# Transformer layer on one core: 48-row loads of the score operands, two tiles of expert work placed after the attention, tile-by-tile last statistics

## What was changed

Loads: each of the six products now has its own place in DRAM, so a side's pieces are stored by three transfers of two pieces for each partition instead of one of three, and each half of a side is loaded by one transfer of 48 rows instead of three of 16. The k side's places change so that strides fit.

Tiles 10 and 11 (steps H10 E10 H11 E11) and the last statistics of group 2 (Z2 V2 F2) leave the attention's plan. In the tail, E10 stands ahead of O3 (group 3's output projection) and E11 between A3 (its turned rows) and P3 (its mha matmuls); O3's constant matmuls go from 9 to 4, P3's two go.

Half sums: DVE, which added the halves of group 3's four tiles, does so for the last two; POOL takes the others. The statistics of a group's normalisation (LN2) wait tile by tile, not for the group's last tile.

```diff
-PLACES = (1, 2, 0)
-Q_PAIRS = (1, 0, 1)
-K_PAIRS = (1, 1, 0)
-PAIR_ROWS = 2 * HD
+PLACES = ((1, 2, 0), (0, 2, 1))
+PRODUCTS = 6
+BOTH_ROWS = PRODUCTS * HD
...
-LAST_TILES = 2 * T - GT
+LAST_TILES = 2 * T - GT // 2
...
-    14: "Z1@0 L2@1 S2@5 R2@5 K2@7 B2@8 H8@10 E8@12", 15: "H9@1 E9@3 H10@4 E10@6 H11@7 E11@9 Z2@12",
+    14: "Z1@0 L2@1 S2@5 R2@5 K2@7 B2@8 H8@10 E8@12", 15: "H9@1 E9@3",
...
-              "E8 E9 E10 E11 Z2 V2 F2")
+              "E8 E9")
...
-        "pe": "O3 A3 P3 C3 L3 R3 K3 B3 E12 E13 E14 E15",
-        "act": "A3 C3 L3 K3 E12 E13 E14 E15",
-        "dve": "O3 X3 P3 M3 L3 R3 K3 B3 E12 E13 E14 E15 Z3 F3",
-        "pool": "X3 P3 C3 B3 E12 E13 E14 E15 Z3",
+        "pe": "E10 O3 A3 E11 P3 C3 L3 R3 K3 B3 E12 E13 E14 E15",
+        "act": "E10 A3 E11 C3 L3 K3 E12 E13 E14 E15",
+        "dve": "O3 X3 E10 P3 E11 M3 Z2 L3 R3 K3 B3 E12 E13 E14 E15 Z3 F3",
+        "pool": "X3 E10 P3 E11 C3 Z2 V2 F2 B3 E12 E13 E14 E15 Z3",
...
-IDLE_WORK = {"C0": (12, 0), "O3": (0, 9), "A3": (0, 3), "P3": (0, 2), "C3": (0, 26), "L3": (0, 4), "R3": (0, 7),
+IDLE_WORK = {"C0": (12, 0), "O3": (0, 4), "A3": (0, 3), "C3": (0, 26), "L3": (0, 4), "R3": (0, 7),
              "K3": (0, 2), "B3": (0, 1)}
...
-        piece = [[v[:, at, :] for at in PLACES] for v in piece_all]
+        piece = [[v[:, at, :] for at in PLACES[1 - w % 2]] for w, v in enumerate(piece_all)]
...
-        piece_dram = nc.dram_tensor("piece_dram", [2, G, PIECES, HD, 2, PAIRS, GW], BF16).ap()
+        piece_dram = nc.dram_tensor("piece_dram", [2, G, PRODUCTS, HD, 2, PAIRS, GW], BF16).ap()
...
-        PACK_DMAS, SHIFT_DMAS = 2 * (len(Q_PAIRS) + len(K_PAIRS)), 2
-        STORE_DMAS = 1
+        PACK_DMAS, SHIFT_DMAS = 4, 2
+        STORE_DMAS = 3
...
                 for half in range(2):
-                    for i, first in enumerate(K_PAIRS if side else Q_PAIRS):
-                        at = HALF * half + PAIR_ROWS * i
-                        src = piece_dram[side, c, first:first + 2, :, half, from_pairs, :]
-                        sp.dma_start(packed[at:at + PAIR_ROWS, c, side, pairs, :],
-                                     src.rearrange("b d p n -> (b d) p n")).then_inc(done, 16)
+                    at = HALF * half
+                    src = piece_dram[side, c, :, :, half, from_pairs, :]
+                    sp.dma_start(packed[at:at + BOTH_ROWS, c, side, pairs, :],
+                                 src.rearrange("b d p n -> (b d) p n")).then_inc(done, 16)
...
                     dst = piece_dram[side, g].rearrange("b d two p n -> (d two p) b n")
-                    sp.dma_start(dst, piece_all[w]).then_inc(piece_out[w % 4], 16)
+                    high_mid = piece_all[w][:, 1:3, :] if side == 0 else piece_all[w][:, 0:3:2, :]
+                    high_low = piece_all[w][:, 0:2, :]
+                    for k in range(2):
+                        part = dst[:, 2 * k:2 * k + 2] if side else dst[:, k:4:2]
+                        sp.dma_start(part, high_mid).then_inc(piece_out[w % 4], 16)
+                    sp.dma_start(dst[:, 4:6], high_low).then_inc(piece_out[w % 4], 16)
...
                 for t in range(GT * g, GT * (g + 1)):
+                    if kind == LN2:
+                        dve.wait_ge(z_ready, T * n + t + 1)
                     ins = dve.bn_stats(stats[:, t, :], src[:, t, :])
...
             def out_stats(n, g):
-                dve.wait_ge(z_ready, T * n + GT * (g + 1))
                 ln_stats_of(LN2, n, g, y)
...
-                        keep_busy(IDLE_WORK[f"{step}{g}"][n], 0 if n else 3)
+                        keep_busy(IDLE_WORK[f"{step}{g}"][n], 4 if n else 3)
```

More of the change, by code:

```diff
@@ L48 @@
 PAIRS = H // 2
-SHIFT_ROW = len(Q_PAIRS) * PAIR_ROWS
+SHIFT_ROW = BOTH_ROWS
 MASK_ROW = SHIFT_ROW + 3
@@ L542, in scale_rows, with close @@
                 pool.tensor_tensor(y[:, group(g), :], y[:, group(g), :], rows_of(g1_rep[:]), ALU.mult).then_inc(y1_rows, 1)
+            def close(g):
+                pool.wait_ge(normed[LN2], EARLY + g + 1)
+                pool.tensor_tensor(y[:, group(g), :], y[:, group(g), :], rows_of(lnb[:, 0, :]), ALU.mult).then_inc(z_part, 1)
+                pool.wait_ge(z_part, G + g + 1)
+                pool.wait_ge(xb_ready, G + g + 1)
+                pool.tensor_tensor(x_tm[:, group(g), :], y[:, group(g), :], xb[1][:, group(g), :],
+                                   ALU.add).then_inc(x_new[2], 1)
             pool.memset(neg_half[:], -0.5).then_inc(prep_pool, 1)
@@ L554, in feed_forward @@
                         ln_rsqrt(LN2, n, g)
+                    elif step == "V":
+                        normalise(LN2, n, g)
                     elif step == "F" and n == 0:
                         ln_rsqrt(ATTN, n, g)
+                    elif step == "F":
+                        close(g)
                     elif step == "D":
```

## The computation

```
x = x + 0.5 * ffn(layernorm(x))
x = x + attn(layernorm(x))
x = x + 0.5 * ffn(layernorm(x))

ffn:  y1 = ln(x + mha(x)) * g1 + b1        # its sequence axis has length 1: mha is one 128x128 matrix
      y2 = ln(y1 + moe(y1)) * g2 + b2      # moe: argmax expert of 8, at most 256 rows each, gate * (h@w1+b1)@w2+b2
attn: scores = rope(q) @ rope(k).T / sqrt(8), rows see only pages (32 rows) up to their own
      out = softmax(scores) @ v @ wo
```

## Where the time went without the edit

| what | before |
|---|---|
| time, 3 runs | 428.95 us median (425.74 to 429.05) |
| profiled execution, its own time | 425.33 us |
| its span | 423.5 us |
| mean granted TensorE clock | 0.981 |
| busy: PE / ACT / DVE / POOL | 92% / 77% / 46% / 30% of the span |
| chain that ended last | PE 55%, ACT 13%, DVE 11%, issue 10%, DMA 4%, POOL 4%, SPq 2% |
| 200 to 250 us (attention): PE / ACT busy | 49.71 / 48.09 of 50.00 us |
| exponentials (L711) | 272, 253.7 us busy |
| copy of group 3's turned rows on ScalarE (L627), mean | 596 ns |
| DMA moved | 21.39 MB, HBM written 4.26 MB |

### Its profile

The page is one execution under the profiler, slowest core; times in us unless marked ns, Lnnn a source line. Parts: engine busy times, 40 slices in busy tenths (PEclk is TensorE's granted clock), DMA queues, the critical chain, the costliest instruction groups (busy, mean ns, idle before and its releaser), DMA issues.

```text
span 423.5 us, 7575 instructions
## 1 busy us (share of the span) xinstructions
PE 389.9 (92%) x2718; PEld 130.9 (31%) x2718; DVE 195.4 (46%) x739; ACT 324.3 (77%) x458; POOL 127.8 (30%) x201
## 2 busy tenths in 40 slices
PE   7889989789969699999999999999999999999990
PEld 3577433234422133222222222222222222113540
DVE  4865688799942333314242232262241322335455
ACT  1245457476689799999999999999999999984131
POOL 1472778663210022100302210062122511126413
PEclk9999999999969999999999999999999999999997
DMA  6890900000997199900000000000000000000000
GB/s 141 282 348 19 135 2 2 0 1 32 171 168 89 44 157 174 127 5 2 0 2 2 0 2 2 0 2 27 0 2 0 2 27 0 2 2 0 27 0 25
DMA packets 14941, 21.39 MB, mean 51 GB/s; under 512 B 2872, under 2 KB 11768, under 8 KB 13816
## 3 DMA queue, kind: packets, MB, share of 16 engines
q1 hardware_dynamic: 14612, 20.76, 23.8%
q0 software_dynamic: 288, 0.10, 0.1%
HBM read 16.60 MB, written 4.26 MB: 49 GB/s over the span
## 4 chain that ended last, share of the span: by engine, by line
PE 55%; ACT 13%; DVE 11%; issue 10%; DMA 4%; POOL 4%; SPq 2%; ACTq 0%; DVEq 0%; POOLq 0%
PE ps L1330 22%; PE ps L1308 13%; ACT arena L711 11%; PE ps L1139 9%; PE ps L1077 2%; DVE stats L736 2%; DMA packed<-piece_dram 2%; DVE arena L826 2%; PE ps L1093 1%; PE ps L1187 1%; PE ps L1113 1%; SPq L413 1%; PE ps L1145 1%; DMA x_tm<-in_x 1%; PE ps L1135 1%
## 5 line engine op out<-in xcount | busy, mean ns | idle before, releaser
L711 ACT ACTIVATE arena<-ps 128x1024 f32<-128x1024 f32 x272 | 253.7, 1066 | 12.9 <-PE ps L1308 12.0
L1330 PE MATMUL ps<-arena,v_st 128*9 128x512 f32 (+3 forms) x1280 | 144.4, 533 | 0.0
L1308 PE MATMUL ps<-packed 51*128 51x512 bf16 (+4 forms) x640 | 93.6, 355 | 9.4 <-issue 3.2
L498 POOL TENSOR_TENSOR rstd<-var_eps,neg_half 128x4 f32<-128x4 f32 x28 | 28.5, 1016 | 133.3 <-DVE var_eps L744 133.3
L1308 PEld LDWEIGHTS ps<-packed 51*128 51x128 bf16 (+1 forms) x640 | 23.3, 94 | 112.0 <-ACT arena L711 95.9
L517 POOL TENSOR_TENSOR arena<-trio 128x256 f32<-128x256 f32 x12 | 8.7, 726 | 96.4 <-DVE trio L826 96.4
L1330 PEld LDWEIGHTS ps<-arena,v_st 128*9 128x9 f32 x1280 | 20.6, 88 | 53.0 <-issue 37.5
L826 DVE SCALAR_TENSOR_TENSOR trio<-ps,arena,trio 128x128 f32<-128x128 f32 x64 | 18.0, 344 | 39.1 <-PE ps L1139 37.2
L1139 PE MATMUL ps<-w,arena 128*128 128x512 f32 x64 | 31.6, 620 | 4.7 <-DVE arena L826 4.7
L1139 PE MATMUL ps<-w,trio 128*128 128x512 f32 x64 | 34.1, 633 | 0.0
L662 ACT ACTIVATE arena<-ps,arena 128x128 f32<-128x128 f32 x64 | 17.9, 367 | 12.8 <-PE ps L1139 7.6
(11 more groups left out here) (146 smaller groups left out, 403.4 us busy)
## 6 DMA issues: line engine op xcount, KB each, us to landing
packed<-piece_dram SPq DMA_DIRECT2D x48, 128.0 KB, 6.2
piece_dram<-packed SPq DMA_DIRECT2D x6, 384.0 KB, 4.1
packed<-in_w1T SPq DMA_DIRECT2D x8, 256.0 KB, 5.0
packed<-in_w SPq DMA_DIRECT2D x8, 256.0 KB, 5.4
trio<-in_rope SPq DMA_DIRECT2D x2, 1024.0 KB, 6.8
packed<-in_template SPq DMA_DIRECT2D x2, 720.0 KB, 12.5
x_tm<-in_x SPq DMA_DIRECT2D x4, 256.0 KB, 5.6
out_rows<-x_tm SPq DMA_DIRECT2D x4, 256.0 KB, 2.3
```

What stands on the lines that cost most here:

```text
L498: pool.tensor_tensor(rstd[:, t], var_eps[:, t], neg_half[:], ALU.pow).then_inc(ln_rstd[kind], 1)
L711: nc.scalar.activation(pexp[:, n % PB, :], ps[:, at:at + 2, :].rearrange("p b n -> p (b n)"), ACT.Exp, scale=SCALE).then_inc(run.exp_done, 1)
L1308: ins = pe.matmul(ps[:, 2 * (n % SLOTS) + b, col:col + w], tile_of(rows, 1, pair, j), packed[rows, c, 0, pair, q - GW * c:q - GW * c + w], ...
L1330: ins = pe.matmul(ps[32 * h:32 * h + VW, 6 + k % OB, q - GW * c:q - GW * c + w], v_st[:, j, GH * g + h, :], pexp[:, n % PB, 512 * b + col: ...
```

## Expected

Bounds: the first chunk's operand transfer, ScalarE's exponentials, and TensorE with its dependent steps behind the attention. Terms -1.5 - 1.9 + 1.5 - 0.65 = -2.6 us, from 428.95 to 426.3 us; predicted 426.2 us, range 421.5 to 429.5.

## On the chip

About level: a run takes 0.49% less time than it did.

| what | before | after |
|---|---|---|
| time, median of 20 runs each | 427.45 us (424.59 to 429.53) | 425.1 us (421.93 to 427.69) |
| ratio | 1 | 0.9951, 95% interval 0.9930 to 0.9972 |
| span of the profiled execution | 423.5 us | 422.5 us |
| mean granted TensorE clock of it | 0.981 | 0.980 |

The account below looks back on a forecast made before the run.

Parts of the forecast that it names:

- E10: Tail: expert matmuls of tile 10; with four constant matmuls they replace nine, about 0.6 us longer.
- E11: Tail: expert matmuls of tile 11; they fill a 0.6 us copy wait and stick out by 1.2 us.
- The start: Chunk 0's operand loads ahead of the attention: they land earlier, most of TensorE's 2.36 us wait goes, 1.5 us off.
- The last attention block: Four expert matmuls leave it; the idle time they cost ScalarE, the bound there, goes: 1.9 us off.
- The tail: Behind the attention: E10 makes it about 0.6 us longer, E11 sticks out by 1.2 us; 1.5 us given back.
- the forecast 0.6: Tail: E10 with four constant matmuls replaces nine, about 0.6 us longer.
- the 0.2 us that the prediction names: Tail: time taken for each constant matmul, 0.2 us, where E10 with four replaces nine.
- the forecast 0.9: Tail: E11 sticks out by 1.2 us, of which some 0.3 us was waited for rstd anyway.
- The end: Statistics tile by tile leave one of four behind the last tile: 0.65 us off.
- The half sums: Last four expert tiles: they bring nothing, since TensorE sets the pace there.

Follow-up runs that it names:

- loads alone, twelve: Kernel before with the new stores and 48-row loads, each load cut by head pairs into three, twelve per chunk: ratio 1.0010 (0.9985 to 1.0035).

## Looking back

### Why the prediction was nearly right in sum and wrong in a step

The prediction was -2.6 us, to 426.2 us (from 428.95 us, the median of three runs, its sum gives 426.35); the runs gave a ratio of 0.9951, -2.1 us from 427.45 us. The sum is close although one of its terms, -1.5 us for an earlier start of the attention, was not won. The other terms add up to -1.05 us, so that the sum came this near is in part luck.

Ten kernels were traced: before, after, and kernels with parts of the change. "Narrow" are the loads of 16 rows, "wide" those of 48; the moved work is tiles 10 and 11 and the last statistics of group 2, placed in the tail; the end is the tile-by-tile statistics with the half sums. The branch is the place behind block 3 where the program tests a flag and TensorE stands over 3 us; "filled" kernels run ten constant matmuls there. Stretches in us, from the start of TensorE's last matmul ahead of the attention to the first exponential behind the branch, on to the fifth, and on to the end of the span:

| kernel | loads | clock behind the branch | to the first exponential | first to fifth | fifth to the end |
|---|---|---|---|---|---|
| before | narrow | full | 28.14 | 4.12 | 272.95 |
| moved work alone | narrow | full | 28.07 | 4.12 | 272.35 |
| end alone | narrow | full | 27.93 | 4.12 | 272.41 |
| change without its loads | narrow | half | 28.33 | 6.26 | 271.85 |
| after | wide | half | 26.98 | 6.62 | 271.77 |
| loads alone | wide | half | 27.78 | 6.33 | 272.97 |
| loads alone, twelve | wide | half | 26.95 | 6.69 | 272.97 |
| before, filled | narrow | half in part | 29.16 | 5.71 | 272.98 |
| loads alone, filled | wide | half in part | 27.76 | 5.66 | 272.90 |
| after, filled | wide | full | 27.36 | 4.12 | 271.83 |

**The main cause of the gain** is that ScalarE's last block is free of the moved work, and that less stands behind the last sum of the experts; no run shows a part of it that the loads carry. From the fifth exponential on, kernels with neither part take 272.9 to 273.0 us whatever their loads are, with the moved work alone 0.6 us less, with the end alone 0.5 us less, and with both 1.1 to 1.2 us less, with or without the wide loads. With the stores and loads of before put back and the rest of the change kept, the kernel took 425.42 us against 425.1 us with them, a ratio to before of 0.9973 (0.9942 to 1.0004). In a fit of all runs' times against their mean granted clock it stands 1.9 ± 0.3 us under before, more than the 1.1 us that its trace shows. What carries the rest of the timed 2.1 us (1.2 to 3.0) isn't shown.

**The start: predicted -1.5 us, wrong.** The wait did shrink, from 2.36 to 0.80 us in the two traces, and as foreseen by the wider loads: cut into twelve again, they left it at 0.99 us. A single pair overstates it: over all ten traces the wait is 1.9 to 2.5 us with narrow loads and 0.8 to 1.5 us with wide ones, 1.1 us less on average. But the loads alone timed at 1.0021, the twelve wide loads at 1.0010; the change over itself without loads is 0.9951 / 0.9973 = 0.9978, and the loads over the kernel before, both with the branch filled, 0.9990 / 1.0025 = 0.9965. Weighted by their intervals, taken as independent (the first two share their runs of before), the four come to 1.0004 ± 0.0015: about 0.2 ± 0.65 us, and -1.5 us is outside. The step that failed is that time won ahead of the attention reaches its end. In the traces it reaches the branch: without filling, the first exponential behind it comes after 28.1 us on average with narrow loads and after 27.2 us with wide ones. Behind the branch, TensorE ran at half clock in the three traces with wide loads, and ScalarE then idled 2.5 to 2.8 us in two short waits where the kernel before idled 0.35 us, so that its fifth exponential came 2.2 to 2.6 us later after the first than at full clock. That takes more than the 0.9 us; behind it nothing more is lost. That wide loads make half clock there likelier isn't shown: it also came in one of four traces with narrow ones, and filling the gap did not settle it. This stays open.

**The last attention block: predicted -1.9 us, right in its cause, somewhat too small in size.** ScalarE waited 2.8 us from 350 to 384 us before and 0.9 us after, and the same 0.9 us with the moved work alone. The last 17 exponentials themselves also took 15.7 us in place of 16.1 us, so that from the fifth exponential behind the branch to the attention's last values it is 236.8 us before and 234.5 us after, 2.3 us less.

**The tail: predicted +1.5 us, right in size, partly for another reason.** From the last values to the transposes of group 3's normalised rows it grew by 1.68 us (12.06 to 13.74 us). Tile 10's matmuls (E10) made the way to the output projection longer by 0.5 us (2.17 to 2.62 us), near the forecast 0.6; that figure needs 0.24 us for a constant matmul, as nine of them in 2.12 us show, and the 0.2 us that the prediction names would give 0.8. Tile 11's (E11) put the mha matmuls of group 3 later by 0.8 us (3.28 to 4.04 us after the projection), near the forecast 0.9 (1.2 less 0.3 that was waited anyway). The other 0.5 us (6.61 to 7.08 us from there to the transposes) was not foreseen: the normalisation of group 3 on VectorE took 2.07 us instead of 1.11 while GpSimd added up tile 11 beside it, and the transposes waited 0.41 us for it beyond the end of the constant matmuls. It took 2.07 to 2.08 us in all four traces with the moved work, and 1.11 us in the traces without it. That GpSimd is the cause is read from these timelines; keeping its sums back was not tried.

**The end: predicted -0.65 us, right.** One statistic of 0.29 us stands behind the last sum in place of four in 0.87 us; the wait there fell by 0.58 us (1.59 to 1.01 us), and with the end alone the kernel's trace is 0.5 us shorter behind the fifth exponential. The half sums change nothing in TensorE's pace, as forecast: the last four tiles take it 7.13 us before, after and with the end alone.

### What to carry to other kernels

Where an engine is bound in a stretch, the price of foreign work in it is about that engine's idle time behind it (1.9 us here, in a stretch that became 2.3 us shorter), not the work's own 4.2 us (four pieces of 1.06 us in the chain of waits), and the same work in a later gap is only free as far as it fits (1.7 us came back here). Time won ahead of a long stretch must be followed through the next place where an engine stops: here 0.9 us reached the branch, and half clock behind it took 2.2 to 2.6 us. Runs of one kernel differed by more than the change is worth, but the same stretch of the program took the same time within 0.1 us in every trace of kernels that do the same work in it. So compare traces from one fixed point of the program to another before a change is credited with time, and use a fit against the clock only where the change does not move the clock itself.

### What the hardware showed beyond that

- **The loads into 16 partitions were slower than those into 48, while the transfer engines looked equally busy.** Busy time in stretches before, in which 16-row loads run (from and to in us, length, busy us and instructions of PE, weight load, DVE, ACT, POOL; then granted clock, DMA share, GB/s):

```profile
110.00:113.00 3.00, 3.00 (x9) 1.06 (x8) 1.98 (x6) 1.62 (x4) 0.00 (x0) 1.00 1.01 139
113.00:116.00 3.00, 2.50 (x7) 0.89 (x6) 3.00 (x6) 2.70 (x5) 0.49 (x1) 1.00 1.05 131
```

and after, with 48-row loads:

```profile
110.00:113.00 3.00, 2.97 (x7) 0.96 (x7) 2.89 (x7) 2.51 (x6) 0.00 (x0) 1.00 1.01 182
113.00:116.00 3.00, 2.39 (x6) 0.93 (x7) 2.41 (x5) 1.97 (x5) 0.84 (x2) 1.00 1.04 195
```

  The DMA share is full in all four; the rate is 131 to 139 GB/s with narrow loads and 182 to 195 GB/s with wide ones. The Trainium skill, page "SBUF — State Buffer", section "Door 1: The DMA port swizzle", says that the rate depends on how many ports the partitions reach, with 104 GB/s for 16 partitions and 196 GB/s for 64 in transfers of 1 MiB. With that rule the trace agrees in direction; its 16-row rate is higher than the page's, and here the measured rate stands.
- **VectorE was slower beside GpSimd in an operation with one tensor input.** Four tensor_scalar took 2.07 us beside GpSimd's sums and 1.11 us without them. The Trainium skill, page "SBUF — State Buffer", section "Who interferes with whom", says that VectorE and GpSimd share a pair of ports, and that a tensor_scalar that uses both of VectorE's ports contends for it. The trace agrees as far as it goes: whether these four use both ports isn't seen in it.
- **The clock of a run goes with more time than the change is worth.** Runs of the kernel before lie between 423.56 us (mean granted clock 0.989) and 429.34 us (0.971) within one comparison: a span of 5.8 us in which the clock goes with most of the scatter, against the 2.1 us of the change.
